# An RWKV block with a mixture of experts on eight cores: the second norm's rows turned by transposing DMA transfers instead of TensorE

## The diff under test

For tiles 0 to 11 the TensorE transposes and ScalarE's copy out of PSUM are gone. ScalarE's queue issues one transposing DMA per tile from `ln2tok` to `ln2T`, right behind the tile's store to DRAM; logits, the first convolution of chunk 2 and the store of the turned chunk wait for its semaphores. The buffer of a normed tile is free when the transfers of two tiles before have landed. Tiles 12 to 15 stay as they were.

```diff
@@ -277,6 +277,7 @@
         s_x1ml = [sem(f"s_x1ml{i}") for i in range(8)]
         s_om = [sem(f"s_om{i}") for i in range(4)]
         s_l2s = [sem(f"s_l2s{i}") for i in range(2)]
+        s_l2x = [sem(f"s_l2x{i}") for i in range(2)]
         s_lts = [sem(f"s_lts{i}") for i in range(2)]
         s_ltl = [sem(f"s_ltl{i}") for i in range(2)]
         s_cw = [sem(f"s_cw{i}") for i in range(ICC)]
@@ -323,6 +324,11 @@
             else:
                 return []
             return [(f, p) for f in range(e + 1, NE) if BUF[f] == BUF[e]][0:1]
+
+        def turned2(eng, c):
+
+            for i in range(2):
+                eng.wait_ge(s_l2x[i], 16 * 2 * (c + 1))
 
         def turned(eng, what, a):
 
@@ -417,10 +423,8 @@
             def turn2(g):
                 c, i = g // 4, g % 4
                 t.wait_ge(s_sc, MS(f"s:ln2n{g}"))
-                if g >= 1:
+                if i > 0:
                     t.wait_ge(s_sc, MS(f"s:l2t{g - 1}"))
-                if i == 0 and 1 <= c <= 2:
-                    t.wait_ge(s_dv, MS(f"v:rkf{c - 1}"))
                 for kc in range(CC):
                     mm = t.transpose(pt[1][:, kc, :], l2tok(g)[:, 128 * kc:128 * (kc + 1)], EYE)
                 PE(mm, f"T2_{g}")
@@ -441,7 +445,10 @@
             def logits(c):
                 if c == 0:
                     t.wait_ge(s_rw, 16)
-                t.wait_ge(s_sc, MS(f"s:l2t{4 * c + 3}"))
+                if c < S_LAST:
+                    turned2(t, c)
+                else:
+                    t.wait_ge(s_sc, MS(f"s:l2t{4 * c + 3}"))
                 if c >= 2:
                     t.wait_ge(s_dv, MS("v:l1t15" if c == 2 else "v:rkf2"))
                 for i in range(4):
@@ -473,8 +480,10 @@
                 if kind == "S":
                     if q == 2:
                         t.wait_ge(s_cw[ic], 16)
-                    if ic == 0 and q >= 2:
-                        t.wait_ge(s_sc, MS(f"s:l2t{4 * q + 3}"))
+                    if ic == 0 and q == 2:
+                        turned2(t, 2)
+                    elif ic == 0 and q == 3:
+                        t.wait_ge(s_sc, MS("s:l2t15"))
                     elif ic == 0:
                         t.wait_ge(s_ltl[q], 16)
                     for kk in range(3):
@@ -591,8 +600,6 @@
                         logits(s - 2)
                     if s >= 2 and d == 3:
                         ranks(s - 2)
-                    if s >= 1 and d - 1 in LN2_AT:
-                        turn2(4 * (s - 1) + LN2_AT[d - 1])
             for what, a in plan:
                 if what == "g":
                     gate(a)
@@ -978,7 +985,7 @@
                 if g >= 14:
                     s_.wait_ge(s_pe, MS("t:wo11_1"))
                 elif g >= 2:
-                    s_.wait_ge(s_pe, MS(f"t:T2_{g - 2}"))
+                    s_.wait_ge(s_l2x[g % 2], 16 * (g // 2))
                     s_.wait_ge(s_l2s[g % 2], 16 * (g // 2))
                 if g >= 12:
                     s_.wait_ge(s_dv, MS(f"v:st2_{g}"))
@@ -992,23 +999,29 @@
                                  bias=st2t(g)[:, 5:6]), f"ln2n{g}")
 
             def land2(g):
+                i = g % 4
+                if i == 0:
+                    s_.wait_ge(s_dv, MS(f"v:xr{S_LAST}"))
+                    turned2(s_, 2)
+                    SC(s_.activation(lnT[:, :, 14:16], ln2T[:, :, 526:528], AF.Copy))
+                s_.wait_ge(s_pe, MS(f"t:T2_{g}"))
+                SC(s_.activation(lnT[:, :, 16 + 128 * i:144 + 128 * i], pt[1], AF.Copy), f"l2t{g}")
+
+            def turn2(g):
                 c, i = g // 4, g % 4
-                if i == 0 and c == S_LAST:
-                    s_.wait_ge(s_dv, MS(f"v:xr{S_LAST}"))
-                elif i == 0 and c >= 1:
-                    s_.wait_ge(s_pe, MS(f"t:lg{c - 1}"))
-                if i == 0 and 1 <= c <= 2:
-                    s_.wait_ge(s_lts[c - 1], 16)
-                if i == 0 and c >= 1:
-                    s_.wait_ge(s_sc, SC.v)
-                    SC(s_.activation(l2dst(g)[:, :, 14:16], ln2T[:, :, 526:528], AF.Copy))
                 if g == 0:
                     s_.wait_ge(s_dv, MS("v:halo"))
-                s_.wait_ge(s_pe, MS(f"t:T2_{g}"))
-                SC(s_.activation(l2dst(g)[:, :, 16 + 128 * i:144 + 128 * i], pt[1], AF.Copy), f"l2t{g}")
-                if i == 3 and c < 2:
-                    s_.wait_ge(s_sc, SC.v)
-                    s_.dma_start(lt_d[c], ln2T[:].rearrange("p k t -> p (k t)")).then_inc(s_lts[c], 16)
+                if i == 0 and c >= 1:
+                    s_.wait_ge(s_pe, MS(f"t:lg{c - 1}"))
+                    s_.wait_ge(s_lts[c - 1], 16)
+                    SC(s_.activation(ln2T[:, :, 14:16], ln2T[:, :, 526:528], AF.Copy), f"hl{c}")
+                    s_.wait_ge(s_sc, MS(f"s:hl{c}"))
+                s_.wait_ge(s_sc, MS(f"s:ln2n{g}"))
+                s_.dma_start_transpose(ln2T[:, :, 16 + 128 * i:144 + 128 * i], l2tok(g)[:]).then_inc(s_l2x[g % 2], 16)
+
+            def keep2(c):
+                turned2(s_, c)
+                s_.dma_start(lt_d[c], ln2T[:].rearrange("p k t -> p (k t)")).then_inc(s_lts[c], 16)
 
             def st_ln2(g):
                 s_.wait_ge(s_sc, MS(f"s:ln2n{g}"))
@@ -1094,10 +1107,8 @@
                     a, b = 4 * (s + 1), 4 * (s - 1)
                     if s >= 2 and d == 3:
                         rex(s - 2)
-                    if s >= 1 and d - 2 in LN2_AT:
-                        land2(b + LN2_AT[d - 2])
                     if s >= 2 and d == 0:
-                        land2(b - 1)
+                        keep2(s - 2)
                     ex_r(n)
                     g1 = a + 1 + d if s < S_LAST and d <= 2 else a + 4 if s + 2 < NCH and d == 7 else None
                     g2 = b + LN2_AT[d] if s >= 1 and d in LN2_AT else None
@@ -1114,7 +1125,7 @@
                     rec_(n)
                     if g2 is not None:
                         st_ln2(g2)
-            land2(11)
+                        turn2(g2)
             for what, a in plan:
                 if what == "si" or what == "g" and a not in LATE:
                     silu(a)
```

## The program it belongs to

```python
x = L0_attn_x                       # (8, 2048, 1024) f32, one batch of 2048 tokens per core
x = x + attn(layernorm(x))          # RWKV-v4 time mix:
    # xk, xv, xr = h * m + shift(h) * (1 - m);  k, v, r = each @ W.T
    # wkv = scan over tokens (p, q, o);  out = (sigmoid(r) * wkv) @ W_output.T
x = x + ffn(layernorm(x))           # h2 = layernorm(x):
    # logits = h2 @ router_w; softmax; top 2 of 16 (15 experts and the identity)
    # each expert: silu(h2 @ gate) * (h2 @ up) @ down, times its weight
    # shared: silu(causal_conv3(h2)) * (h2 @ shared_up) @ shared_down
```

## Where the time went without the edit

| what | value |
|---|---|
| time, median of 3 runs | 809.2 us (805.21 to 816.43) |
| time of the profiled execution | 805.72 us |
| its span on the slowest core, core 2 | 804.0 us |
| PE, DVE, ACT busy over the span | 81%, 52%, 39% |
| from 150 to 195 us (45 us): PE, DVE, ACT busy | 35.44, 40.48, 34.28 us |
| from 278 to 320 us (42 us): PE, DVE, ACT busy | 32.47, 34.18, 30.90 us |
| DMA share in 150 to 195, 278 to 320, 320 to 345 us | 0.59, 0.39, 1.01 |
| ACT copy of a turned tile (L1008) to ln2T | 12 times, 1.024 us |
| the chain that ended last, scatter-adds `out<-ysb,idxS` | 20% of the span |
| order at the end of the units, PE | last turn at 317.48, logits at 322.31, then output products to 335 us |

### Profiler output for the unedited kernel

The page is one execution under the profiler, slowest core; times in us unless marked ns, Lnnn a source line. Parts: engine busy times, 40 slices in busy tenths (PEclk is TensorE's granted clock), DMA queues, the critical chain, the costliest instruction groups (busy, mean ns, idle before and its releaser), DMA issues.

```text
span 804.0 us, 12189 instructions; the slowest of 8 cores (789.1 to 804.0 us)
## 1 busy us (share of the span) xinstructions
PE 654.8 (81%) x3848; PEld 333.0 (41%) x3848; DVE 415.4 (52%) x749; ACT 315.8 (39%) x581; POOL 208.9 (26%) x253
## 2 busy tenths in 40 slices
PE   2687599769777985999999799939976999869892
PEld 1242144335332442454455345524542555434550
DVE  6899988989798887656143122212212222122331
ACT  6682387968483268430013122212212223121231
POOL 1010000000052007043324163315313335312232
PEclk9999899989897999899999899969997999998997
DMA  9889477766649942999989999999999999999766
GB/s 215 153 200 153 79 158 175 172 167 123 137 110 200 219 94 43 165 186 173 197 251 164 239 172 170 221 196 159 168 204 175 181 168 162 179 180 159 133 117 104
DMA packets 31400, 133.07 MB, mean 166 GB/s; under 512 B 6820, under 2 KB 6948, under 8 KB 23520
## 3 DMA queue, kind: packets, MB, share of 16 engines
q0 software_dynamic: 19776, 88.94, 68.2%
q1 hardware_dynamic: 8960, 36.91, 14.9%
q10 hardware_dynamic: 2592, 6.36, 2.1%
HBM read 160.29 MB, written 48.12 MB: 259 GB/s over the span
## 4 chain that ended last, share of the span: by engine, by line
PE 45%; DMA 20%; DVE 15%; issue 10%; ACT 8%; POOL 1%; DVEq 0%; ACTq 0%; POOLq 0%
DMA out<-ysb,idxS 20%; PE ps L482 9%; PE ps L401 7%; PE ps L437 5%; PE ps L575 5%; PE ps L491 5%; PE ps L511 5%; PE ps L543 3%; PE ps L508 3%; DVE EV L692 2%; DVE mix L652 2%; DVE PQ L686 2%; DVE mix L660 1%; DVE PQ L684 1%; PE ps L564 1%
## 5 line engine op out<-in xcount | busy, mean ns | idle before, releaser
L401 PE MATMUL ps<-mix,wqkv 128*128 128x512 bf16 x768 | 183.8, 397 | 34.0 <-DVE mix L660 24.9
L401 PEld LDWEIGHTS ps<-mix,wqkv 128*128 128x128 bf16 x768 | 75.8, 101 | 130.8 <-issue 54.2
L1045 ACT ACTIVATE sg<-ps 128x320 f32<-128x320 f32 (+1 forms) x76 | 35.2, 469 | 185.6 <-PE ps L491 93.4
L1205 POOL DMA_INDIRECT out<-ysb,idxS x45 | 69.6, 1546 | 124.5 <-issue 43.5
L491 PE MATMUL ps<-xgT,wt 128*128 128x320 bf16 x480 | 79.3, 310 | 25.3 <-ACT sg L1045 25.3
L837 DVE TENSOR_SCALAR ysb<-ps,tabS 128x512 f32<-128x512 f32 (+1 forms) x45 | 33.7, 748 | 113.8 <-PE ps L575 61.7
L575 PE MATMUL ps<-wt,hE 128*128 128x512 bf16 (+1 forms) x360 | 88.5, 378 | 4.4 <-ACT ysb L1060 0.9
L511 PE MATMUL ps<-xgT,wt 128*128 128x320 bf16 x480 | 78.2, 307 | 0.0
L794 DVE TENSOR_TENSOR hE<-sg,ps 128x320 bf16<-128x320 f32 x60 | 28.9, 487 | 85.5 <-PE ps L511 83.1
L1060 ACT ACTIVATE ysb<-ps,tabS 128x512 f32<-128x512 f32 (+1 forms) x45 | 30.9, 686 | 103.6 <-DMA out<-ysb,idxS 54.3
L491 PEld LDWEIGHTS ps<-xgT,wt 128*128 128x128 bf16 x480 | 47.1, 101 | 52.7 <-issue 32.2
(11 more groups left out here) (172 smaller groups left out, 884.5 us busy)
## 6 DMA issues: line engine op xcount, KB each, us to landing
wt<-ew POOLq DMA_DIRECT2D x36, 1024.0 KB, 26.0
wb_d<-ew POOLq DMA_DIRECT2D x9, 1024.0 KB, 9.4
wt<-wb_d SPq DMA_DIRECT2D x9, 1024.0 KB, 12.8
xr<-x SPq DMA_DIRECT2D x15, 512.0 KB, 5.5
wqkv<-wqkv POOLq DMA_DIRECT2D x8, 768.0 KB, 8.7
x1r<-x SPq DMA_DIRECT2D x11, 512.0 KB, 8.2
out<-x1r SPq DMA_DIRECT2D x9, 512.0 KB, 5.1
ln_d<-ln2tok ACTq DMA_DIRECT2D x16, 256.0 KB, 6.6
```

Of the source, the lines that this page charges most:

```text
L401: mm = t.matmul(ps[:, bank, :], wqkv[:, d, b, kc, :], mix[s % 2][:, b, kc, :], start=(kc == 0), stop=(kc == CC - 1))
L1045: SC(s_.activation(sg[n % 2][:, 0:w], ps[:, 2 * (n % 2), 0:w], AF.Silu), f"si{n}")
L1205: g_.indirect_dma_start(out_d[:], bass.IndirectOffsetOnAxis(ap=idxS[0:w, q:q + 1], axis=0), ysb[n % NY][0:w, :], None, bounds_check=last, ...
```

## Expected

The prediction took the loop of TensorE, ScalarE and VectorE, with VectorE fullest, to bound chunks 1 to 3. Sum: 809 - 5 (waits gained) + 3 (issues) + 5 (tile 11) = 812 us, range 800 to 838 us.

## On the chip

The kernel now needs 4.8% more time.

The kernel after takes 852.28 us (median of 10 runs; 809.76 us before in the same comparison). The ratio is 1.048, with a 95% interval of 1.0418 to 1.0542: slower by about 4.8%, 39 us. The ratio uses undisturbed executions alone; the medians also hold some in which part of the chip ran at a lower clock, and so they lie 42.5 us apart. The prediction was 812 us with a range up to 838 us.

What follows compares the result with a forecast made beforehand.

Steps and rivals of the forecast that it cites:

- Where it acts, VectorE is the fullest, and the removed waits are mostly slack: Units of chunks 1 to 3: VectorE busy 40.48 of 45 us; of TensorE's removed waits (14.4 and 4.2 us) about 5 us gained.
- The issue costs 1.5 to 2.5 us, some 3 us on the loop: ScalarE's queue: each of twelve transposing issues assumed 1.5 to 2.5 us against the copy's 1.0 us, costing about 3 us.
- Store and transfer land 10 to 12 us after the issue: Transfer stands behind the tile's store (6.5 us to land); both take 10 to 12 us, hidden in most units.
- Tile 11 costs about 5 us at the logits, since the next use of the others is far off: Logits of chunk 2: tile 11 lands at about 327 us against the copy's 322.1 us, so TensorE stands about 5 us longer.
- The way to the other side: Issue holds ScalarE's queue 4 us or more, or transfers over 15 us; stall spreads, about 840 us; slower by over 2%: 0.35.
- The scatter-adds absorb a little: Later in the chain, the scatter-adds (20% of the span) can absorb a little of the delay; no size given.

## Looking back

### Why the prediction was wrong

The prediction said 812 us, no change to speak of; the kernel took 852.28 us, slower by 4.8%.

**Main cause.** A transposing transfer of one tile (128 tokens, 256 KB) goes out as 1024 packets of 256 bytes. Where bulk loads are in the DMA engines too, these small packets and the large ones take turns. In the kernel after, from 344 to 364 us on core 6, the DMA view has

```profile
DMA packets 622, 2.42 MB, mean 121 GB/s; under 512 B 336, under 2 KB 336, under 8 KB 336
...
q0 software_dynamic: 313, 2.34, 70.8%
q10 hardware_dynamic: 309, 0.07, 6.3%
```

313 packets on GpSimd's queue (2.34 MB of weights) and 309 on ScalarE's (0.07 MB, the rest of tile 11). These 0.07 MB took 20 us. From the first bulk packet to the end of tile 11's transfer the eight cores had 282 to 588 small packets beside 235 to 361 of bulk, between one and two small ones for each large one. Two tiles met such loads and were awaited soon: tile 11, the last of chunk 2, landed 24.7 us after its issue, and tile 7, the last of chunk 1, 39.3 us after its issue. The engines stood for them: TensorE 17.1 us at the logits of chunk 1 and 30.1 us at those of chunk 2, ScalarE 31.7 us before it stored the turned chunk 1. When only the order was altered, so that the bulk loads were issued after these two tiles had landed, the whole change took 804.68 us, 1.0012 of the kernel before (0.9993 to 1.0032). With these two tiles alone turned by TensorE again it took 806.93 us (1.0024, 0.9981 to 1.0067). That it is the number of packets, and not in the main the transposing, was seen with plain transfers of the same bytes: in rows of 256 bytes the kernel took 830.41 us (1.0339), and tile 7's packets 24.5 to 27.2 us; in rows of 2 KB it took 802.51 us (0.9971), and tile 7's packets 1.9 to 9.9 us. Tile 11 met hardly a bulk packet in the 2 KB rows, so the packets of tile 7, and not the two times, weigh the size of the rows. The Trainium skill, "DMA: Bandwidth & Descriptors", in the section on queues, rings and completion order, says that each DMA engine goes round robin between its queues a packet at a time, and that such a packet is typically a group of some 9 to 17 descriptors. The taking of turns agrees with the 313 against 309; that groups of this size take turns no run here shows.

**Where it acts, VectorE is the fullest, and the removed waits are mostly slack.** Nothing speaks against it, but no run shows it alone. With tiles 7 and 11 turned by TensorE and ten by transfers, TensorE's 14.4 us of waits for ScalarE's copies at the transposes were gone and the ratio was 1.0024 (0.9981 to 1.0067). The 5 us counted as gained did not show: the logits of chunk 1 began later, by 4.5 us in the median over the cores. With plain transfers in rows of 2 KB, whose issues are shorter, they began at 264.2 us in the median, before at 263.3 us.

**The issue costs 1.5 to 2.5 us, some 3 us on the loop.** The size was assumed and about right in the median, 1.711 us, with 1.291 to 4.417 us on core 6. The sum was too low. The twelve issues held ScalarE's queue 24.1 us there (24.1 to 28.2 us over the cores), against 12.3 us of copies that fell away. The loss of about 4 us in the loop goes with that, where the forecast's terms for the loop gave a gain of 2 us. In the time it did not show, neither with ten transfers (1.0024) nor with all twelve and the bulk loads held (1.0012).

**Store and transfer land 10 to 12 us after the issue.** This is the step that failed first, for two of the twelve tiles: 39.3 and 24.7 us. The ten others landed in 3.1 to 14.2 us on the cores whose trace has them all, those of chunk 2 in 3.1 to 7.3 us. The estimate took the store's 6.5 us as a measure of the transfer, but that store moves 128 packets of 2 KB and the transfer 1024 of 256 bytes. And it took one landing for all twelve tiles, where the table of the profile before had the DMA engines at a share of 1.01 from 320 to 345 us, next to tile 11, and four weight loads needed 34.0 us in the median. The same view of the kernel before has, from 317 to 345 us, the stores of a tile at 17.9 us to landing in place of 6.5 us; that stretch, and not the median of all chunks, was the one to take the term from.

**Tile 11 costs about 5 us at the logits, since the next use of the others is far off.** Tile 11 was the right place to look, and 5 us was the right size only without bulk loads: with these held, TensorE waited 8.9 us at the logits of chunk 2, before 4.2 us. Among them it waited 30.1 us. That cost some 21 us (2.6%), by the 1.048 of the whole change against the 1.0216 with the loads behind tile 11 held. For tile 7 the step was wrong: ScalarE came for it, ahead of the store of the turned chunk, at 251.2 us, only 8 us after the issue, and TensorE at 265.5 us, 22 us after it, where it landed after 39.3 us. Tile 7 accounts for the other 17 us (2.2%): with the loads behind it held as well, the ratio fell from 1.0216 to 1.0012. SyncE issues six loads of 512 KB from 241.46 us on, GpSimd casts 1 MB of weights at 246.16 us, and the transfer was issued at 243.13 us, between them.

**The way to the other side.** The prediction named transfers of over 15 us, so the direction of the risk was seen; but it had the delay spread through the loop by the wait for the tile buffer, twelve times 2 us. The trace of the kernel after shows on no core a wait of ScalarE for a transfer to free that buffer; the delay came in a few stands at the consumers of two tiles. The 840 us of that way lay outside the stated range, too, which ended at 838 us, and the kernel took longer than either.

**The scatter-adds absorb a little.** Something behind the loop absorbed a little; whether it is the scatter-adds was not tested. On the slowest cores the logits of chunk 2 came 43.4 us late and the span grew by 39.9 us. In the medians over the cores it is 39.6 and 35.2 us.

### What to carry to other kernels

In these runs a transfer of 1024 small packets was quick (1.3 to 1.8 us) only where no bulk load was in the DMA engines: ask for each use what bulk load is issued within a few microseconds of it, and count packets, not bytes alone. If it must be there, hold the bulk loads on its landing; here that cost nothing, and the kernel took 1.0012 of the time before. And the waits that were removed bought nothing that could be set against the risk: the versions with transposing transfers and no late landing ended at the time of before.

### What the runs showed that was not expected

- The loss hangs on half a microsecond. With plain transfers in 256-byte rows, the cores whose first bulk packet came 1.7 us or more after the transfer's first were through in 1.3 us; where it came after 0.8 to 1.0 us, 350 to 400 packets were left and took 18 to 20 us more.
- The transposing slows the bulk loads as well. The first 1 MB of the shared expert's weights landed in 8.5 to 12.2 us over the cores before and in 23.2 to 29.2 us beside the transposing transfer. With plain 256-byte rows it landed in 10.7 to 11.1 us on the four odd cores, where 350 to 400 small packets were still beside it. This goes with the plain transfers' 1.034 against 1.048, besides their shorter issues (0.63 us against 1.71 us in the median); which of the two it is was not separated. The Trainium skill, "Advanced Engine Details and Errata", section on the X-bar transpose, says that transposing DMAs on TRN2 are as fast as regular ones. For the transfer itself that agrees: alone its packets took 1.4 to 1.8 us against 1.3 us, and among the bulk loads behind tile 11 19.4 to 24.9 us against 19.2 to 21.2 us. For the loads beside it the kind of transfer made the difference above.
- The issue of a transposing transfer is not constant on ScalarE's queue. Tile 1's took 4.1 to 8.1 us over the cores of the kernel after, where others took 1.3 us; the plain ones in rows of 256 bytes took 0.6 to 1.0 us in the same place. The cause is open.
- TensorE's granted clock fell while it stood: 0.50 of full speed, the 1.2 GHz level, from 341 to 366 us, where it had 0.29 us of work, and 1.00 in the same stretch before. It came with the stand and cost little: the matmuls of the output product behind the stand took 11.78 us (the trace has 47 of the 48), before 11.92 us.
